# Output bias copied by GpSimd into the row buffers; down weights cast into DRAM during attention and loaded as bf16, later and further apart

**Profiler page.** The page is one execution under the profiler, slowest core; times in us unless marked ns, Lnnn a source line. Parts: engine busy times, 40 slices in busy tenths (PEclk is TensorE's granted clock), DMA queues, the critical chain, the costliest instruction groups (busy, mean ns, idle before and its releaser), DMA issues.

```text
span 1143.8 us, 31512 instructions; the slowest of 8 cores (1130.2 to 1143.8 us)
## 1 busy us (share of the span) xinstructions
PE 1087.2 (95%) x11490; PEld 682.4 (60%) x11582; DVE 558.1 (49%) x1161; ACT 703.1 (61%) x967; POOL 221.5 (19%) x294
## 2 busy tenths in 40 slices
PE   7999999999999999998999679999999999999997
PEld 3676676756776676764555345654466654566743
DVE  0333434434344434334678446663476663466733
ACT  0598899989989999896867435530255530255500
POOL 5001101111011100013210334420144420143400
PEclk9999999999999999998999889999999999999999
DMA  9946434364443533369984895642255542276411
GB/s 133 156 75 138 103 95 110 82 131 92 98 108 82 123 103 79 94 165 310 224 201 139 223 261 171 206 171 83 84 201 208 215 160 74 83 258 221 169 56 56
DMA packets 63966, 164.20 MB, mean 144 GB/s; under 512 B 24576, under 2 KB 30848, under 8 KB 62912
## 3 DMA queue, kind: packets, MB, share of 16 engines
q0 software_dynamic: 25520, 73.54, 30.3%
q1 hardware_dynamic: 38144, 88.30, 22.6%
q10 hardware_dynamic: 144, 0.26, 0.1%
HBM read 155.53 MB, written 35.39 MB: 167 GB/s over the span
## 4 chain that ended last, share of the span: by engine, by line
PE 88%; DMA 6%; issue 3%; DVE 2%; ACT 1%; DVEq 0%; POOLq 0%; POOL 0%; ACTq 0%; SPq 0%
PE ps_s L1184 19%; PE bank_o L1120 12%; PE ps_s L1088 11%; PE ps_s L1061 7%; PE ps_u L1014 7%; PE ps_u L993 7%; PE ps_u L1004 5%; PE ps_u L1061 4%; PE bank_o L1061 4%; DMA wa<-wsd 4%; PE ps_u L1184 3%; PE ps_u L1035 3%; PE bank_o L1184 2%; PE ps_s L1035 1%; DMA o_allT<-o_nat 1%
## 5 line engine op out<-in xcount | busy, mean ns | idle before, releaser
L1261 ACT ACTIVATE PT<-ps_s 128x1024 bf16<-128x1024 f32 x510 | 488.1, 1024 | 56.0 <-PE ps_s L1088 49.8
L1120 PEld LDWEIGHTS bank_o<-V,PT 128*128 128x128 bf16 x4080 | 154.8, 98 | 47.8 <-issue 26.5
L1120 PE MATMUL bank_o<-V,PT 128*128 128x65 bf16 x4080 | 177.7, 194 | 1.9 <-issue 1.2
L1088 PE MATMUL ps_s<-Q2T,K2T 64*128 64x256 bf16 (+1 forms) x2736 | 159.0, 244 | 4.4 <-ACT PT L1261 3.1
L1184 PE MATMUL ps_s<-x1T,wa 128*128 128x384 bf16 (+1 forms) x860 | 143.4, 321 | 0.0
L958 POOL TENSOR_TENSOR tm<-tm 128x384 f32<-128x384 f32 (+1 forms) x72 | 67.5, 957 | 333.8 <-ACT tm L1291 333.7
L1088 PEld LDWEIGHTS ps_s<-Q2T,K2T 64*128 64x128 bf16 x2736 | 91.1, 94 | 52.3 <-issue 39.3
L1184 PE MATMUL ps_s<-bs,wa 128*128 128x384 bf16 (+1 forms) x724 | 117.5, 317 | 0.1
L1184 PEld LDWEIGHTS ps_s<-x1T,wa 128*128 128x128 bf16 x860 | 85.0, 99 | 50.3 <-issue 3.8
L1184 PEld LDWEIGHTS ps_s<-bs,wa 128*128 128x128 bf16 x724 | 70.7, 98 | 40.6 <-issue 0.4
L993 PE MATMUL ps_u<-x,wk_sb 128*128 128x512 bf16 (+1 forms) x336 | 83.3, 371 | 9.4 <-issue 4.6
(11 more groups left out here) (108 smaller groups left out, 1238.5 us busy)
## 6 DMA issues: line engine op xcount, KB each, us to landing
wa<-wsd SPq DMA_DIRECT2D x72, 896.0 KB, 6.4
wsd<-ws POOLq DMA_DIRECT2D x24, 896.0 KB, 4.5
xq_sb<-bo POOLq DMA_DIRECT2D x17, 512.0 KB, 14.5
xq_sb<-xq POOLq DMA_DIRECT2D x17, 512.0 KB, 10.9
y<-y SPq DMA_DIRECT2D x16, 512.0 KB, 2.7
ws<-wg POOLq DMA_DIRECT2D x24, 256.0 KB, 4.8
ws<-wu POOLq DMA_DIRECT2D x24, 256.0 KB, 5.1
wd_sb<-wd POOLq DMA_DIRECT2D x6, 1024.0 KB, 12.0
```

Source lines behind the costliest of these rows:

```text
L1088: inst = pe.matmul(ps_s[m % 3][:, i, c:c + 128 * n], K2T[rows, p % 2, kc * 128:(kc + 1) * 128], Q2T[rows, p % 2, q:q + 128 * n], start=Tru ...
L1120: inst = pe.matmul(ps_o[:, qt, k, :], PT[:, m % NSLOT, k, c:c + 128], V2[:, (p // 2) % 2, kc, 2 * (p % 2) + k, :], start=(kc == 0 and qt = ...
L1261: act.activation(PT[:, no % NSLOT], ps_s[no % 3][:], AF.Exp, scale=SCALE).then_inc(sem_exp, 1)
```

**Old kernel.**

- time, median of 3 (lowest to highest): 1142.53 us (1142.08 to 1143.46)
- the profiled execution: 1145.41 us, its span 1143.8 us on core 0
- spans of cores 0, 2, 4, 6 (role 0): 1143.8, 1139.6, 1136.9, 1142.3 us
- spans of cores 1, 3, 5, 7 (role 1): 1132.6, 1140.4, 1132.5, 1130.2 us
- core 0: TensorE busy, ScalarE, VectorE, GpSimd: 95%, 61%, 49%, 19%
- core 0: the six loads of `wd_sb`: issued from 633.3 to 674.6 us, 1024 KB landed each (2 MB read), 7.6 to 12.7 us to landing
- core 0: the loads `wa<-wsd` from 560 to 760 us: 26, 4.9 / 8.0 / 18.9 us to landing (least, median, most)
- core 0: `xq_sb<-bo`, `xq_sb<-xq`: 17 of each, 512 KB, 14.5 and 10.9 us to landing, issued from 500.5 to 589.4 us
- core 0: DMA share, 200 to 500 us: 0.38 to 0.48
- core 0: first and last matmul of a down projection: 758.1 and 1137.2 us

**Reference program.**

```python
scores = jnp.einsum('bhsd,bhtd->bhst', Q, K) * scale      # causal, softmax -> w
o = jnp.einsum('bhst,bhtd->bhsd', w, V)
...
x = _layernorm(x + (o @ Wo + bo))
...
wg, wu, wd = w_gate / 127, w_up / 127, w_down / 127       # int32, 3072 x 1024 each
h = jax.nn.silu(jnp.einsum('bsd,hd->bsh', x, wg)) * jnp.einsum('bsd,hd->bsh', x, wu)
x = _layernorm(x + jnp.einsum('bsh,dh->bsd', h, wd))
```

**Change tried.**

- `bo` is loaded once into its own buffer `bo_sb` for row tiles from the sixth on, and GpSimd copies it into the row buffer (`fill`) before the `xq` rows are accumulated onto it; the first five row buffers still get `bo` by DMA.
- Six DMAs in GpSimd's queue during attention read the int32 down weights and write them as bf16 into DRAM (`wdd`), without a wait.
- `wd_sb` is loaded from `wdd` by SyncE's queue, which also carries the `wa` loads. In the plan's clock the six loads stand 12, 23, ..., 67 us after the output rows instead of 5, 11, ..., 35 us.
- VectorE waits once for all copies before it writes the sums `bs`, which lie over `bo_sb`.

```diff
--- before.py
+++ after.py
@@ -307,6 +307,7 @@
             clock += self.CHANGE
 
         loads = [(-2, ('fetch', 0)), (-1, ('fetch', 1))]
+        loads += [(first + 5 + (last - first) * c // 6, ('down', c)) for c in range(6)]
         for p in range(2, NPAIR):
             loads.append((max(g for u, g in done_at.items() if u[0] in 'KQ' and u[1] == p - 2), ('qk', p)))
         for a in range(2, 4):
@@ -557,7 +558,7 @@
                 for a in (2, 3):
                     at(now + 1.0, self.sp, ('A', a))
         for c in range(6):
-            at(now + 5 + 6 * c, self.pool, ('w', c))
+            at(now + 12 + 11 * c, self.sp, ('w', c))
         waiting += [top - 2, top - 1, top]
         for qt in range(3):
             at(now + 12, self.sp, ('r', qt))
@@ -655,6 +656,7 @@
         d[name] = nc.dram_tensor(name, list(shape), dt, kind="ExternalInput").ap()
     y = nc.dram_tensor('y', [NQ, EMB], F32, kind="ExternalOutput").ap()
     wsd = nc.dram_tensor('wsd', [2, NJ, 128, 7, 512], BF16, kind="Internal").ap()
+    wdd = nc.dram_tensor('wdd', [128, NHC, EMB], BF16, kind="Internal").ap()
     x1d = nc.dram_tensor('x1d', [NQ, EMB], BF16, kind="Internal").ap()
 
     es.enter_context(nc.sbuf_tensor('arena', [128, 207 * KB], mybir.dt.uint8))
@@ -684,7 +686,10 @@
     sem_wss = sem('sem_wss')
     sem_wa = [sem(f'sem_wa{i}') for i in range(4)]
     sem_wd = sem('sem_wd')
-    sem_bo = [sem(f'sem_bo{i}') for i in range(11)]
+    sem_bo = [sem(f'sem_bo{i}') for i in range(5)]
+    sem_bof = sem('sem_bof')
+    sem_fill = sem('sem_fill')
+    sem_wdd = sem('sem_wdd')
     sem_xq = [sem(f'sem_xq{i}') for i in range(11)]
     sem_unit = sem('sem_unit')
     sem_ev = sem('sem_ev')
@@ -736,6 +741,7 @@
     PT = place('PT', 168.5, [128, NSLOT, 2, 512], BF16)
     o_nat = place('o_nat', 203.5, [128, NOUT, 2, 128], BF16)
     y1 = place('y1', 152.5, [128, 2, EMB], F32)
+    bo_sb = place('bo_sb', 64, [128, EMB], F32)
     ident = place('ident_sb', 206, [128, 128], BF16)
     mask_sb = place('mask_sb', 206.25, [128, 128], BF16)
     bv_sb = place('bv_sb', 199.5, [128, 4, 256], F32)
@@ -835,6 +841,12 @@
                     if no >= 4:
                         sp.wait_ge(sem_m, plan.product_no[no - 4, 7])
                     sp.dma_start(wa[:, no % 4], wsd[m, j]).then_inc(sem_wa[no % 4], 16)
+                elif what == 'w':
+                    if no == 0:
+
+                        normed(sp, role.nset - 1)
+                        sp.wait_ge(sem_wdd, 16 * 6)
+                    sp.dma_start(wd_sb[:, 4 * no:4 * no + 4], wdd[:, 4 * no:4 * no + 4]).then_inc(sem_wd, 16)
                 elif what == 'r':
                     if no == 0:
 
@@ -874,9 +886,15 @@
             def load_bo(qt):
                 pool.dma_start(xq_sb[xq_slot(qt)][:], d['bo']).then_inc(sem_bo[xq_slot(qt)], 16)
 
+            def fill(qt):
+                pool.tensor_copy(xq_sb[xq_slot(qt)][:], bo_sb[:]).then_inc(sem_fill, 1)
+
             def add_rows(qt):
                 slot = xq_slot(qt)
-                pool.wait_ge(sem_bo[slot], 16 * (qt // 11 + 1))
+                if qt < 5:
+                    pool.wait_ge(sem_bo[slot], 16)
+                else:
+                    pool.wait_ge(sem_fill, qt - 4)
                 pool.dma_start(xq_sb[slot][:], d['xq'][qt * 128:(qt + 1) * 128],
                                accum_op=ALU.add).then_inc(sem_xq[slot], 16)
 
@@ -912,6 +930,8 @@
                     load_v(no)
                 elif what == 'fetch':
                     fetch(no)
+                elif what == 'down':
+                    pool.dma_start(wdd[:, 4 * no:4 * no + 4], d['wd'][:, 4 * no:4 * no + 4]).then_inc(sem_wdd, 16)
                 else:
                     keep(no)
 
@@ -928,25 +948,18 @@
 
             pool.wait_ge(sem_unit, plan.all_done('K', 7))
             pool.wait_ge(sem_unit, plan.all_done('Q', 7))
+            pool.dma_start(bo_sb[:], d['bo']).then_inc(sem_bof, 16)
+            pool.wait_ge(sem_bof, 16)
             for qt in range(5, 11):
-                load_bo(qt)
-            for qt in range(5, 11):
+                fill(qt)
                 add_rows(qt)
             for qt in range(11, role.nset):
 
                 pool.wait_ge(sem_ev, plan.done('W', qt - 11, 1))
-                load_bo(qt)
-                if qt > 11:
-                    add_rows(qt - 1)
-            add_rows(role.nset - 1)
+                fill(qt)
+                add_rows(qt)
 
             for what, no in plan.pool:
-                if what == 'w':
-                    if no == 0:
-
-                        normed(pool, role.nset - 1)
-                    pool.dma_start(wd_sb[:, 4 * no:4 * no + 4], d['wd'][:, 4 * no:4 * no + 4]).then_inc(sem_wd, 16)
-                    continue
                 n = plan.mats[no][2][2]
                 t = tm[:, no % 2, :, 0:n]
                 if what == 'e':
@@ -1435,6 +1448,9 @@
                     qa, qb, _ = role.groups[half]
                     first = plan.tiles_in_attention
                     if half == 0:
+                        if c == 0:
+
+                            dve.wait_ge(sem_fill, role.nset - 5)
                         tile = (qb + c + n - 1) // 128
                         if tile < first:
                             dve.wait_ge(sem_ev, plan.done('T', tile))
```

**Predicted.** TensorE was taken to bound nearly the whole span, but to lack product weights at core 0's first pass. 15.4 us waits + 5 us clock, less 4 to 5 us, gave 1142.5 - 15 = 1127.5 us, range 1120 to 1136.

**After the run.** About level: a run takes 0.41% more time than it did.

The change made the kernel a little slower: 1149.36 us against 1144.23 us for the kernel before on the same chips (medians of 20 runs each), a ratio of 1.0041 with a 95% interval of 1.0029 to 1.0053, so about 5 us more. Medians here are over all executions, and ratios over those in which neither half of the chip ran at a lower granted clock, so a ratio can differ a little from the quotient of two medians. The profiled execution took 1148.08 us, its slowest core 1146.5 us; the role 0 cores took 1145.5, 1140.8, 1146.5 and 1145.8 us, the role 1 cores 1135.6, 1133.9, 1133.0 and 1133.8 us.

What follows compares the result with a forecast made beforehand.

Steps and rivals of the forecast that it cites:

- The product weights stop waiting once the casting loads leave the network stage: First pass, core 0, gate and up products: 15.4 us waits plus 5 us clock, less 4 to 5 us: about 15 us saved.
- The casts in attention fall where the DMA engines have more than half of their time free.: Attention: the down-weight casts were expected to run in free DMA time; no cost for them entered the sum.
- The bias copies bring 0 to 2 us and are left out of the sum.: Output rows: copies only relieve the DMA engines, TensorE hardly waits for rows there; 0 to 2 us, not summed.
- The other role falls about as far, so no core holds the rest back.: Core 3, other role: waits 14.4 us for the same product weights, so falls about as far as core 0.
- The way to the slower side that was named, down weights going ahead of product weights in one queue, 20 us.: Network products: TensorE waits out six loads, 3.4 us each, 20 us; ends about 1148 us; slower by over 0.2%: 0.06.
- The 305 GB/s taken as what the DMA engines can reach: Core 0, 640 to 660 us: rate reached with DMA engines full; 281 GB/s expected after the change stays under it.

**Why the prediction was wrong.**

Main cause: the change puts all six casts of the down weights into GpSimd's queue within 3 us at the start of attention, and the burst keeps the DMA engines full to about 130 us, where they were half free from 60 us on before. The casts alone, added to the kernel before in that place, took 1162.73 us against 1142.26 us, 20.5 us more, and that is more than the other parts of the change save. With the casts spread over attention and the rest of the change left as it is, the kernel took 1132.15 us, 0.9906 of the kernel before, where the change as made took 1.0041.

- **The product weights stop waiting once the casting loads leave the network stage (15.4 us of waits and 5 us of clock, less 4 to 5 us that stay, so 15 us).** Right, in mechanism and in size. The waits on core 0 fell from 15.4 to 2.3 us. The granted clock of its first products was 0.86 before (640 to 700 us) and 0.97 in the same work after (660 to 720 us). From the first product to the down projection core 0 needed 116.4 us in place of 132.4, 16.0 us less. Against a kernel with the same early casts and nothing else of the change, the changed kernel saves 15.8 us (1.0041 / 1.0181 = 0.9862).
- **"The casts in attention fall where the DMA engines have more than half of their time free."** This is the step that failed. It put the cost of the casts at nothing. It took the placing expression at its face, as a spread over attention, and did not follow its two names, which a loop above it reuses. What the runs showed in its place is a cost of 20.5 us for the casts as placed, against the 15 us that the rest saves. In the trace the six casts are issued from 21.2 to 23.7 us on core 0, while the loads of `x` still fill the engines. The page of the kernel before shows this too: its DMA row is at 9 in the first two slices, and the shares of 0.38 to 0.48 that were relied on are those of 200 to 500 us.
- **A mean share was used for a burst.** The 6 MB written cost about 53 us of all DMA engines: after the change they write 119 GB/s at a share of 1.01 (80 to 100 us), and 6.3 MB / 119 GB/s = 53 us. Spread over 345 us of attention the casts raise the share from 0.47 to 0.56 (89 to 434 us); in one burst they are a queue of 50 us and more, which delays later loads and stores: a store of gate weights in the same queue took 33.2 us to land, where it took about 4 before.
- **DMA work off the critical path was taken as free while the engines have time.** In this kernel the side job (fetch, sums, store of the gate and up weights) shares VectorE's queue with masks and evictions. When its fetch is late, VectorE stops, and TensorE soon after: 3.7 us on core 0 and 8.4 us on core 2 of the changed kernel, and 24.9 us in one piece on core 0 where the same burst was put into the middle of attention, a kernel that took 1159.41 us. The other part of the loss are gaps of TensorE that no recorded wait explains, 8.7 us on core 0, all where the DMA share is close to 1.0. Around the gaps the granted clock was low too: 0.83, 0.91 and 0.96 in the three stretches from 80 to 140 us, over 18.5, 15.2 and 14.6 busy us, which is 3.1 + 1.4 + 0.6 = some 5 us. Together 3.7 + 8.7 + 5 = 17.4 us, of the 19.1 us by which the network began later on core 0.
- **The bias copies bring 0 to 2 us and are left out of the sum.** Rightly left out: with the bias part alone the ratio was 1.0012 (0.9995 to 1.0030), so no gain that can be measured.
- **The other role falls about as far, so no core holds the rest back.** Right for the one core that was read, too much for the role. Core 3 lost all of its 14.4 us of waits and needed 18.7 us less for its first products; but cores 1 and 7 had waited 6.1 us before, and cores 1, 5 and 7 needed only 7.0 to 10.1 us less. It cost little, since the spans of the role 1 cores were some 6 us shorter before: with the casts spread the eight cores lie between 1123.5 and 1130.3 us in the profiled execution, and the last of them is core 5, of role 1.
- **The way to the slower side that was named, down weights going ahead of product weights in one queue, 20 us.** Not what happened: one wait of 2.3 us on core 0, and none there with the casts spread. The 305 GB/s taken as what the DMA engines can reach was no limit: with bf16 weights they moved 372 GB/s at a share of 0.95. The slower side came from the casts, which the prediction did not have among its rivals.

With the casts spread as the expression reads, 1132.15 us was reached, within the predicted range and 4.6 us over the point given. Two things can make up the difference, and no run parts them: single casts still cost something (4.4 us put to issue on core 0, 1.2 us before), and the smaller gain of role 1.

What stays open: whether the gaps without a recorded wait are late instruction blocks. Their spacing of about 244 recorded instructions or a multiple of it, on all eight cores, speaks for it; no run separates it from another effect. It also stays open whether the casts harm by filling the DMA engines or by standing in the same queue as the side job's transfers. The loads of `x` fill the engines too, at a share of 1.17 from 20 to 60 us before the change, without such gaps on core 0; and no run put the casts into another queue or slowed them down.

**What to carry to other kernels.**

When a change moves DMA work to a place "with room", find out at which microsecond each transfer will be issued, by following the values of the placing code, and not the share of the stage; six casts at once cost 20.5 us where the same six casts one at a time cost a few (at most 2.5 to 6.2 us on the role 0 cores). A queue of DMAs that nobody waits for delays those that somebody does wait for: look which later transfers stand behind it and which in-order engine waits for them. The warning sign here was a stretch of 60 us with DMA share 1.0, longer than the slack of the side job, though TensorE used none of that data. And read more than one core of a role before you say what the role will gain: the core that was read here had waited 14.4 us, two others 6.1.

**What the runs showed of the hardware.**

- A casting DMA from DRAM to DRAM, int32 to bf16, writes about 119 GB/s with all DMA engines busy (share 1.01), where loads of bf16 `wa` and `wd_sb` into the on-chip memory moved 372 GB/s at a share of 0.95. One cast of 1024 KB of output then costs about 9 us of all engines (an estimate: 1.05 MB at 119 GB/s; the software queue's share of the whole span gives the same, 34.7% of 1158.6 us with the casts alone against 30.3% of 1143.8 us, 55 us for six). Issued one at a time it cost less, 6 to 7 us: the share from 89 to 434 us rose by 0.09 to 0.10 for five casts.
- The burst on GpSimd's queue also slowed the transfers of SyncE's queue: the median of the transposing `o_allT` loads issued between 60 and 140 us rose from 4.5 to 14.1 us on core 0 (22.2 us with the casts alone), while a store of 896 KB on GpSimd's own queue took 33.2 us in place of 3.9. The Trainium skill, "DMA: Bandwidth & Descriptors", section "Issuing engines are not separate DMA queues", says that DMAs of all issuing engines run interleaved on the same 16 DMA engines; this trace agrees.
- With every engine stopped for 20 us (320 to 340 us of the kernel with the burst in the middle) the granted TensorE clock was 0.50, the 1.2 GHz level, and the next stretch averaged 0.81.
- Without a recorded wait TensorE stopped for up to 4.6 us at a time, at counts of about 244 recorded matmuls and weight loads or a multiple of it, while casts filled the DMA engines (21 stretches on the eight cores of the changed kernel).
